# Cross-attention and expert feed-forward block: threshold search that prepares all next candidates, later token lists made ahead of the first expert, gathers spread between scatters

**Profile.** The page is one execution under the profiler, slowest core; times in us unless marked ns, Lnnn a source line. Parts: engine busy times, 40 slices in busy tenths (PEclk is TensorE's granted clock), DMA queues, the critical chain, the costliest instruction groups (busy, mean ns, idle before and its releaser), DMA issues.

```text
span 380.4 us, 8388 instructions
## 1 busy us (share of the span) xinstructions
PE 295.5 (78%) x3049; PEld 179.1 (47%) x3049; DVE 210.8 (55%) x598; ACT 184.8 (49%) x311; POOL 219.0 (58%) x215
## 2 busy tenths in 40 slices
PE   1379998899999999886978889895999999691000
PEld 1246766676767777664433334442744444330000
DVE  2557899999999999993278886980000000000000
ACT  1125876677777777764564444432345445130000
POOL 4515677777777776668211111176477888866661
PEclk9999999999999999999999999988599999896555
DMA  8513111122121111111298000002222333233331
GB/s 232 149 30 89 34 34 60 42 66 62 61 69 59 59 59 52 51 43 46 60 332 162 28 28 28 29 0 57 62 59 43 45 49 36 43 28 28 28 28 14
DMA packets 41476, 23.61 MB, mean 62 GB/s; under 512 B 10216, under 2 KB 39528, under 8 KB 41448
## 3 DMA queue, kind: packets, MB, share of 16 engines
q1 hardware_dynamic: 30536, 15.90, 14.7%
q0 software_dynamic: 5632, 4.33, 8.9%
q10 hardware_dynamic: 5280, 3.01, 2.9%
HBM read 12.09 MB, written 6.42 MB: 49 GB/s over the span
## 4 chain that ended last, share of the span: by engine, by line
DVE 26%; PE 24%; POOL 20%; issue 15%; DMA 5%; ACT 5%; ACTq 2%; DVEq 1%; SPq 0%; POOLq 0%
POOL out L550 12%; POOL Pn L527 8%; DVE mx L601 6%; DVE sums L615 6%; PE psS L869 5%; DVE junk L696 4%; DMA out<-yo,idx 3%; PE psO L880 3%; DVE Pn L607 3%; PE psS L821 2%; PE psJ L1042 2%; PE psJ L994 2%; PE psJ L950 2%; ACT PTs L375 2%; ACTq L333 1%
## 5 line engine op out<-in xcount | busy, mean ns | idle before, releaser
L460 POOL TENSOR_TENSOR Pn<-Pn,rsum 128x1024 f32<-128x1024 f32 x32 | 60.8, 1902 | 43.8 <-DVE rsum L618 43.4
L353 ACT ACTIVATE hT<-psS,bias_c 128x512 f32<-128x512 f32 x64 | 46.6, 728 | 67.2 <-PE psS L869 66.9
L550 POOL DMA_INDIRECT out<-yo,idx x32 | 50.0, 1564 | 18.6 <-DMA out<-yo,idx 10.1
L527 POOL DMA_INDIRECT Pn<-gather_table,idx x32 | 36.5, 1142 | 20.6 <-DVE idx L773 11.6
L794 DVE TENSOR_TENSOR yo<-psT,Pn 128x512 f32<-128x512 f32 x8 | 5.5, 692 | 76.8 <-DMA out<-yo,idx 52.1
L615 DVE TENSOR_REDUCE sums<-Pn 128x16 f32<-128x1024 f32 x32 | 38.4, 1199 | 6.5 <-ACT Pn L380 6.5
L601 DVE TENSOR_REDUCE mx<-psS 128x16 f32<-128x1024 f32 x32 | 38.9, 1216 | 5.4 <-PE psS L821 5.4
L607 DVE TENSOR_TENSOR Pn<-psS,mx 128x1024 f32<-128x1024 f32 x32 | 39.2, 1225 | 2.7
L518 POOL TENSOR_TENSOR yo<-yo,X 128x512 f32<-128x512 f32 x8 | 10.1, 1266 | 52.8 <-ACT yo L369 52.7
L833 PE MATMUL psT<-cst,Pn 128*128 128x128 f32 x256 | 37.9, 280 | 3.3 <-POOL Pn L460 1.5
L375 ACT COPY PTs<-psT 128x512 f32<-128x512 f32 x64 | 35.8, 590 | 7.6 <-PE psT L833 7.5
(11 more groups left out here) (131 smaller groups left out, 468.3 us busy)
## 6 DMA issues: line engine op xcount, KB each, us to landing
Kbd<-KT SPq DMA_DIRECT2D x64, 32.0 KB, 1.8
gather_table<-xh SPq DMA_DIRECT2D x16, 128.0 KB, 1.9
X2T<-x2Ts SPq DMA_DIRECT2D x16, 128.0 KB, 2.1
w<-W SPq DMA_DIRECT2D x1, 2048.0 KB, 9.1
w<-W SPq DMA_DIRECT2D x8, 256.0 KB, 6.7
out<-yo SPq DMA_DIRECT2D x8, 256.0 KB, 2.3
cin<-ctx SPq DMA_DIRECT2D x15, 128.0 KB, 2.3
X<-x ACTq DMA_DIRECT2D x3, 512.0 KB, 8.6
```

Source lines behind the costliest of these rows:

```text
L353: nc.scalar.activation(hT[:, m], psS[:, m], ACT.Gelu_apprx_tanh, bias=bias_c[:, b:b + 1]).then_inc(q["a_h"], 1)
L460: nc.gpsimd.tensor_tensor(pn, pn, rsum[:, pr].unsqueeze(2).to_broadcast([P, H, S]), ALU.mult).then_inc(q["pl_pn"], 1)
L527: pool.indirect_dma_start(out=gx[:, e % NG, i, :], out_offset=None, in_=table[:, :], in_offset=bass.IndirectOffsetOnAxis(ap=idx[:, e, i:i ...
L550: pool.indirect_dma_start(out=out_rows, out_offset=bass.IndirectOffsetOnAxis(ap=idx[:, e, i:i + 1], axis=0), in_=yo[:, e % 2, i, :], in_of ...
```

**Timings so far.**

| | us |
|---|---|
| median of 3 executions | 381.79 (377.09 to 382.4) |
| profiled execution: its time, its span | 382.22, 380.4 |
| TensorE busy | 295.5 (78%) |
| VectorE busy | 210.8 (55%) |
| GpSimd busy | 219.0 (58%) |
| GpSimd, 32 gathers (L527) | 36.5, mean 1142 ns |
| GpSimd, 32 scatters (L550) | 50.0, mean 1564 ns |
| start of the first scatter of experts 0 to 7 | 289.20, 301.82, 314.46, 327.11, 336.87, 346.52, 356.22, 365.71 |
| granted TensorE clock, 196.5 to 244.5 / 244.5 to 274.2 / 274.2 to 289.2 / 289.2 to 332.8 / 332.8 to 380.4 | 1.00 / 0.76 / 0.91 / 0.96 / 0.63 |

**Reference program.**

```python
def ffn(x, ...):                                   # T = 4096, E = 8, capacity = T / E = 512
    probs = softmax(einsum('gsd,de->gse', x, gate))
    flat_probs = probs.transpose(2, 0, 1).reshape(E, T)
    scores, token_idx = top_k(flat_probs, k=capacity)
    tok = x.reshape(T, D)[token_idx]
    h = gelu(einsum('ecd,edh->ech', tok, W1) + b1[:, None, :])
    out_tok = einsum('ech,ehd->ecd', h, W2) + b2[:, None, :]
    routed = zeros.at[token_idx.reshape(-1)].add((out_tok * scores[..., None]).reshape(E * capacity, D))
    return routed + gelu(x @ Ws1 + bs1) @ Ws2 + bs2
x = x + cross_attention(layernorm(x), ctx, mask)
x = x + ffn(layernorm(x))
```

**Modification.** In the search, VectorE now builds all 16 possible next candidates (4 outcomes by 4 next digits) while TensorE sums the counts, picks among them with a product of 16 elements, and reduces straight to the next four candidates: two operations behind the sum in place of three. The masks gtm and eqm are written in order and pr8 is read with a stride, in place of the other way round. TensorE makes part 1 of the lists ahead of gathering in the first expert, and not inside it. The residual of the last two shared blocks (6 and 7) is added by VectorE straight from PSUM; before, ScalarE copied it out and GpSimd added. On GpSimd four experts and a half are gathered ahead of the first scatter, and the rest between scatters in pieces of two or four.

```diff
@@ -46,7 +46,7 @@
 SEARCH = BITS // 2
 NA, NBL = 16, 32
 PARTS = ((0, 2), (2, E))
-GAHEAD = 5
+NBP = NB - 2
 NG = 7
 ROW = D + E
 KG = 48
@@ -143,6 +143,8 @@
         pr8 = sb("pr8", [P, NT, E])
         prT = sb("prT", [P, 2 * P])
         cand = sb("cand", [P, 4], I32)
+        cand2 = sb("cand2", [P, 4, 4], I32)
+        kept2 = sb("kept2", [P, 4, 4])
         cur = sb("cur", [P, 1])
         junk = sb("junk", [P, 3, 2 * P], BF16)
         cnt = sb("cnt", [P, 4], BF16)
@@ -311,7 +313,10 @@
             sp.dma_start(tab_v[:, :, D:ROW], pr8[:]).then_inc(q["p_st"], 16)
 
             for b in range(NB):
-                sp.wait_ge(q["pl_ys"], b + 1)
+                if b < NBP:
+                    sp.wait_ge(q["pl_ys"], b + 1)
+                else:
+                    sp.wait_ge(q["v_ys"], b - NBP + 1)
                 sp.dma_start(out_v[:, NI * b:NI * b + NI, :], yo[:, b % 2]).then_inc(o_st[b % 2], 16)
             for p in range(2):
                 sp.wait_ge(o_st[p], 16 * (NB // 2))
@@ -351,7 +356,7 @@
                     nc.scalar.activation(pe_[:], pe_[:], ACT.Exp).then_inc(q["r_prs"], 1)
                 b = R_BS1 + m if n < NB else R_B1 + NM * (n - NB) + m
                 nc.scalar.activation(hT[:, m], psS[:, m], ACT.Gelu_apprx_tanh, bias=bias_c[:, b:b + 1]).then_inc(q["a_h"], 1)
-                if m == 2 and 0 < n < NB:
+                if m == 2 and 0 < n <= NBP:
                     shared_out(n - 1)
 
             def gathered(e):
@@ -438,7 +443,6 @@
                 if e == 0:
                     y_evac(act, n - 1)
                     gathered(0)
-                    shared_out(n - 1)
                 for m in range(NM):
                     hidden_out(n, m)
                     if m == 2 and 0 <= e < E - 1:
@@ -517,31 +521,18 @@
                 pool.wait_ge(q["a_ys"], b + 1)
                 nc.gpsimd.tensor_tensor(yo[:, b % 2], yo[:, b % 2], X[:, NI * b:NI * b + NI, :], ALU.add).then_inc(q["pl_ys"], 1)
 
-            def gather(e):
-                if e >= NG:
+            def gather(e, i0=0, i1=NI):
+                if e >= NG and i0 == 0:
                     pool.wait_ge(q["v_yo"], e - NG + 1)
 
                 pool.wait_ge(q["l_ld"], 1 if e < PARTS[0][1] else 2)
-                for i in range(NI):
+                for i in range(i0, i1):
                     pool.indirect_dma_start(
                         out=gx[:, e % NG, i, :], out_offset=None, in_=table[:, :],
                         in_offset=bass.IndirectOffsetOnAxis(ap=idx[:, e, i:i + 1], axis=0)).then_inc(g_ld[e % NG], 16)
 
-            for b in range(NB - 2):
-                residual(b)
-            for p in range(2):
-                pool.wait_ge(tab_st[p], 16 * (NU // 2))
-            pool.wait_ge(q["p_st"], 16)
-            gather(0)
-            residual(NB - 2)
-            residual(NB - 1)
-            for e in range(1, GAHEAD):
-                gather(e)
-            for p in range(2):
-                pool.wait_ge(o_st[p], 16 * (NB // 2))
-            for e in range(E):
+            def scatter(e):
 
                 pool.wait_ge(q["v_yo"], e + 1)
                 if e:
@@ -550,8 +541,31 @@
                     pool.indirect_dma_start(
                         out=out_rows, out_offset=bass.IndirectOffsetOnAxis(ap=idx[:, e, i:i + 1], axis=0),
                         in_=yo[:, e % 2, i, :], in_offset=None, compute_op=ALU.add).then_inc(sc_st[e % 2], 16)
-                if e + GAHEAD < E:
-                    gather(e + GAHEAD)
+            for b in range(NBP):
+                residual(b)
+            for p in range(2):
+                pool.wait_ge(tab_st[p], 16 * (NU // 2))
+            pool.wait_ge(q["p_st"], 16)
+            for e in range(4):
+                gather(e)
+            gather(4, 0, 2)
+            for p in range(2):
+                pool.wait_ge(o_st[p], 16 * (NB // 2))
+            scatter(0)
+            gather(4, 2, 4)
+            scatter(1)
+            gather(5)
+            scatter(2)
+            gather(6, 0, 2)
+            scatter(3)
+            gather(6, 2, 4)
+            gather(7, 0, 2)
+            scatter(4)
+            gather(7, 2, 4)
+            for e in range(5, E):
+                scatter(e)
             for p in range(2):
                 pool.wait_ge(sc_st[p], 16 * NI * (E // 2))
 
@@ -697,22 +711,31 @@
                                                       accum_out=cnt[:, j:j + 1])
                     ins.then_inc(q["s_cnt"], 1)
 
-                dve.wait_ge(q["s_tot"], k + 1)
-                nc.vector.scalar_tensor_tensor(out=kept[:], in0=psT[:, 1, 0:4], scalar=float(CAP), in1=cand[:].bitcast(F32),
-                                               op0=ALU.is_ge, op1=ALU.mult).then_inc(q["s_upd"], 1)
-                dve.wait_ge(q["s_upd"], 2 + 3 * k + 1)
-                nc.vector.tensor_reduce(cur[:], kept[:], AX.X, ALU.max).then_inc(q["s_upd"], 1)
-                dve.wait_ge(q["s_upd"], 2 + 3 * k + 2)
                 if k + 1 < SEARCH:
-                    nc.vector.tensor_tensor(cand[:], kb[:, k + 1], cur[:].bitcast(I32).to_broadcast([P, 4]), ALU.bitwise_or).then_inc(q["s_upd"], 1)
+                    nc.vector.tensor_tensor(cand2[:], kb[:, k + 1].unsqueeze(2).to_broadcast([P, 4, 4]),
+                                            cand[:].unsqueeze(1).to_broadcast([P, 4, 4]), ALU.bitwise_or).then_inc(q["s_upd"], 1)
+                    dve.wait_ge(q["s_tot"], k + 1)
+                    dve.wait_ge(q["s_upd"], 2 + 3 * k + 1)
+                    nc.vector.scalar_tensor_tensor(out=kept2[:], in0=psT[:, 1, 0:4].unsqueeze(1).to_broadcast([P, 4, 4]), scalar=float(CAP),
+                                                   in1=cand2[:].bitcast(F32), op0=ALU.is_ge, op1=ALU.mult).then_inc(q["s_upd"], 1)
+                    dve.wait_ge(q["s_upd"], 2 + 3 * k + 2)
+                    nc.vector.tensor_reduce(cand[:].bitcast(F32), kept2[:], AX.X, ALU.max).then_inc(q["s_upd"], 1)
+                else:
+                    dve.wait_ge(q["s_tot"], k + 1)
+                    nc.vector.scalar_tensor_tensor(out=kept[:], in0=psT[:, 1, 0:4], scalar=float(CAP), in1=cand[:].bitcast(F32),
+                                                   op0=ALU.is_ge, op1=ALU.mult).then_inc(q["s_upd"], 1)
+                    dve.wait_ge(q["s_upd"], 2 + 3 * k + 1)
+                    nc.vector.tensor_reduce(cur[:], kept[:], AX.X, ALU.max).then_inc(q["s_upd"], 1)
+                    dve.wait_ge(q["s_upd"], 2 + 3 * k + 2)
 
             nc.vector.tensor_copy(thr_b[:], cur[:].to_broadcast([P, P])).then_inc(q["s_fin"], 1)
             dve.wait_ge(q["t_thr"], 1)
             nc.vector.tensor_copy(thr[:], psT[:, 1, 0:E]).then_inc(q["s_fin"], 1)
             dve.wait_ge(q["s_fin"], 2)
-            tb = thr[:].unsqueeze(1).to_broadcast([P, NT, E])
-            nc.vector.tensor_tensor(gtm[:].rearrange("p e c -> p c e"), pr8[:], tb, ALU.is_gt).then_inc(q["r_m"], 1)
-            nc.vector.tensor_tensor(eqm[:].rearrange("p e c -> p c e"), pr8[:], tb, ALU.is_equal).then_inc(q["r_m"], 1)
+            tb = thr[:].unsqueeze(2).to_broadcast([P, E, NT])
+            pv = pr8[:].rearrange("p c e -> p e c")
+            nc.vector.tensor_tensor(gtm[:], pv, tb, ALU.is_gt).then_inc(q["r_m"], 1)
+            nc.vector.tensor_tensor(eqm[:], pv, tb, ALU.is_equal).then_inc(q["r_m"], 1)
 
             def ranks(name):
 
@@ -773,6 +796,12 @@
                 nc.vector.tensor_scalar(idx[:, e0:e1], psT[:, 1, 0:(e1 - e0) * NI].rearrange("p (e i) -> p e i", i=NI),
                                         float(T // 2), None, ALU.add).then_inc(q["l_ld"], 1)
 
+            def residual(b):
+                dve.wait_ge(q["t_yo"], b + 1)
+                dve.wait_ge(o_st[b % 2], 16 * (b // 2))
+                nc.vector.tensor_tensor(yo[:, b % 2], psT[:, 0].rearrange("p (a d) -> p a d", a=NI), X[:, NI * b:NI * b + NI, :],
+                                        ALU.add).then_inc(q["v_ys"], 1)
             one_hot_low(0)
             one_hot_high(0, 0, NA)
             one_hot_low(1, 0, 10)
@@ -781,8 +810,10 @@
             list_out(0)
             one_hot_low(1, 12, NBL)
             one_hot_high(1, 0, NA)
+            residual(NBP)
             list_parts(1)
             list_out(1)
+            residual(NBP + 1)
 
             for e in range(E):
                 dve.wait_ge(q["t_yo"], NB + e + 1)
@@ -883,7 +914,8 @@
                 pe.wait_ge(q["a_yy"], n + 1)
                 if n == 0:
                     pe.wait_ge(q["a_x2t"], NU)
-                wait(pe, "a_ys", min(n, NB))
+                wait(pe, "a_ys", min(n, NBP))
+                wait(pe, "v_ys", min(n, NB) - NBP)
                 wait(pe, "v_yo", n - NB)
                 for i in range(NI):
                     ins = tr(psT[:, 0, P * i:P * i + P], yT[:, P * i:P * i + P], ident)
@@ -901,7 +933,7 @@
                 if k == 0:
                     pe.wait_ge(q["r_prT"], 1)
                 pe.wait_ge(q["s_cnt"], 3 * (k + 1))
```

(19 more changed lines are left out.)

**Outcome.** Faster: a run takes 4.2% less time than it did.

| | before | after |
|---|---|---|
| median, us | 381.43 (377.09 to 382.4, 4 executions) | 364.42 (363.96 to 365.3, 4 executions) |
| ratio | | 0.9577, 95% interval 0.9512 to 0.9641 |
| span of the profiled execution, us | 380.4 | 363.5 |
| search: first count to thresholds on VectorE | 193.68 to 230.26 | 192.61 to 224.88 |
| first indices / second indices (DVE idx) | 248.89 / 273.76 | 242.69 / 258.65 |

The account below looks back on a forecast made before the run. The prediction took GpSimd's back-to-back gathers and scatters from 274 us as the limit: a first scatter 12 us earlier plus 1 us from the gaps behind it, 13 us off 381.8, gives 368.8 us, range 364 to 374.

Parts of the forecast that it names:

- GpSimd sets the end from its first scatter on: From 274 us GpSimd issues gathers and scatters back to back; earlier stages count only by its first scatter's start, 289.20 us.
- The search gives 3 us: Search: the candidate operation, 0.17 us and a gap, leaves VectorE's chain; most steps become TensorE's; 3 us over 15 steps.
- The masks halve but gain 0.9 us: Masks after the search: 1.30 us for the first should halve, but a TensorE quarter stands there: 0.9 us.
- The first gather's 6.78 us are VectorE's one-hot tables: First gather on GpSimd: it ended as VectorE's tables did, so it starts near 246.2 and ends near 253.
- Early lists and no residuals on GpSimd bring the first scatter to 277: Second indices near 261 instead of 273.76, no wait for two residuals; first scatter near 277, 12 us earlier.
- Two gathers hide in a landing: Gaps between experts' scatters: two gathers, 2.5 us, fit the bare 4.4 us gap; seven gaps 33 instead of 34 us.
- TensorE just keeps up with experts 6 and 7: TensorE gets them near 326 and 339; an expert takes 8 to 12 us, scatters are 11.9 us apart.
- the strongest rival: Late gather halves starve TensorE, its clock stays at half, last three experts some 6 us late: 386 us; slower 0.02.

**Why the prediction was right, and where it missed.**

The time fell by 4.2%, from 381.4 to 364.4 us, where 368.8 (364 to 374) was predicted: inside the range, at its fast end. The main cause: the second token lists come ahead of the first expert, and GpSimd no longer has two residual additions between its gathers. Together they brought the first scatter 8.0 us closer to the first indices, the first token numbers that VectorE writes: 40.31 us before, 32.27 us with both and the gathers left whole. GpSimd issues scatters and gathers almost without a gap from there on, so what moves its first scatter moves the end.

The forecast was a gain of 13 us and the span fell by 16.9. The difference is 1.3 us more in the search, 0.9 us more between first indices and first scatter, 0.5 us more in the steps between scatters, and 1.1 us by which the code ahead of the search, which is unchanged, happened to end earlier in this trace.

1. **GpSimd sets the end from its first scatter on, and all before counts by that start.** Right. The first scatter moved by 15.45 us (289.20 to 273.75) and the span by 16.9. With the old search and masks put back the first scatter came 5.0 us later and the span grew by 6.4 (1.4 of it by the clock, see 7): nothing absorbed it.

2. **The search gives 3 us, because most steps become TensorE's own.** The steps did become TensorE's (1.97 us, and 2.30 us in every fourth, which also turns a block back), but the term was mis-sized: 4.31 us (36.58 to 32.27). Nor do the forecast's own step lengths give 3 us: 2.15 us against three of 2.0 and one of 2.4 is under 1 us over 15 steps. What failed is that the candidate operation was priced at 0.17 us, as most of them were. In every fourth step it took 0.81 us, and the forecast overlooked that line. Before the change it lay always beside GpSimd's residual:

```profile
205.00 0.80 DVE L707 TENSOR_TENSOR cand<-kb,cur 128x4 int32<-128x4 int32 x1
```

```profile
204.52 1.27 POOL L518 TENSOR_TENSOR yo<-yo,X 128x512 f32<-128x512 f32 x1 [8.12 <-ACT yo L369]
```

   It ended as the addition did (205.80 against 205.79). With the old search and that addition cut to 2 columns all candidate operations took 0.16 us and the search was 2.45 us shorter: more than half of the 4.31 us is this collision, and the rest, 1.9 us, is the shorter chain. So the mechanism that the forecast had in mind gave 1.9 us, and one that it did not see made up for that. The new search makes its candidates 0.6 us before the addition starts (201.85 against 202.44), and what then runs beside it is not slowed. The Trainium skill, "SBUF — State Buffer", section "Who interferes with whom", says that a VectorE instruction with two SBUF inputs contends with a GpSimd instruction that reads SBUF, and that one with at most one SBUF input, outside the two-port modes, does not. By that rule, the trace agrees: kb and cur are both in SBUF and took 0.81 us; the product with psT (0.17), the reduction (0.17) and the counts (0.48) ran at their usual length beside the addition.

3. **The masks halve but gain 0.9 us, since a TensorE quarter stands in their place.** Right: 1.30 to 0.62 us for the first, and 0.82 us less from thresholds to first indices.

4. **The first gather's 6.78 us are VectorE's one-hot tables, so it moves with them.** Right, and a rival, a fixed cost of the first indirect transfer, would have moved it in the same way: the traces before and after could not tell them apart. In a kernel where VectorE built those tables only after the first expert's gathers had landed, the first gather took 1.23 us. In all the other traces it ended 1.1 us behind the tables (250.63 against 249.53 after the change). The tables alone do not explain it, though: later gathers that ran beside tables of either kind took 0.94 and 0.95 us, and why only the first is held stays open.

5. **Early lists and no residuals on GpSimd bring the first scatter to 277.** It came at 273.75. The second indices came at 258.65, not 261, which is the longer gain of the search and 1.07 us of scatter ahead of it; the first expert took 14.0 us from its gathering in (258.89) to its scaled output (272.89), near the lower end of the 13 to 17 us counted, as the granted clock was 0.67 up to 264 and 1.00 from there on. What the forecast did not say is that the two moves need each other. With the lists put back inside the first expert, or with the residuals put back on GpSimd, the stretch from first indices to first scatter was 38.59 us, both times. That is 1.7 us less than before, and two gathers fewer stand in it, worth 2.5 us by their spacing of 1.25: by that count either move alone gives nothing (neither was run alone with the gathers left whole). In the one GpSimd waits for the second indices, in the other for the last shared block, which TensorE turns back behind the lists.

6. **Two gathers hide in a landing (the wait until the scatters before have arrived): 1 us.** The seven steps sum to 75.05 us instead of 76.51, so the size is nearly right, but two wrong prices made it. From one expert's first scatter to the next one's, steps with two gathers between them take 10.1 us, those with four 12.6 and bare ones, with none, 9.7: two gathers are not free but cost 0.4 us, and four cost 2.9 us and not 1.0. The forecast set a bare gap of 4.4 us against one of 5.4 us with gathers. In the trace before, 5.4 us is the time from the end of the fourth scatter of a group to the next group; 4.4 us is that from the end of the third, and from the end of the fourth the bare gap is 2.6 us. With whole gathers they summed to 76.52, and the first scatter came 1.2 us later. The pieces were worth 2.7 us in all by the traces.

7. **TensorE just keeps up with experts 6 and 7.** Only just: expert 6's output was ready at 338.64 and its first scatter started at 339.19. The forecast's times were off by the same slip as in 6: it had scatters 11.9 us apart and the two experts arriving near 326 and 339, and they were 10.7 us apart on average and arrived at 318.1 and 330.7. Starved late experts were the mechanism of the strongest rival, and it is real. TensorE was idle for 12.2 us before expert 6 arrived and did the first 4 us of it at a granted clock of 0.50, which delayed no scatter. Before expert 7's last gather landed it was idle for 1.7 us, and its clock held. In four of the six other kernels run, each the changed one with one or two parts altered, that second wait was 2.8 to 3.1 us, the granted clock was down to between 0.50 and 0.59 some 2 to 4 us after its end, and expert 6's scatter came 1.4 us later. In these four the clock had come back sooner during expert 6, so TensorE had finished sooner and waited longer. It costs 1.4 us, far from the 17 us that the rival needed.

**What to carry to other kernels.**

Where an in-order engine sets the end, follow its queue: moving one waited-for item forward gives nothing while a second item in the queue waits for something that the move has pushed back, and here both had to go to gain 8 us. Read the longest of a group of small operations beside its median (0.81 against 0.16 us here) and look at what the neighbouring engine does in that moment. Pieces of work put into a landing wait are nearly free (0.4 us for two gathers here), until they delay the input of the next engine long enough that its clock falls.

**What the runs showed of the hardware.**

- A VectorE operation of 4 elements took 0.81 us beside a GpSimd addition that reads SBUF, and 0.16 us without it; operations with one input in PSUM were not held.
- The first gather issued by GpSimd, while VectorE built f16 tables, took 6.78 us, against 1.23 us with VectorE idle, and ended 1.1 us behind the tables. Later gathers beside such tables took 0.94 and 0.95 us. The Trainium skill, "SBUF — State Buffer", section "SBUF: two separate sides", describes such a hold, GpSimd kept from writing descriptors by a two-port operation of VectorE; the runs agree in that the first gather was long only with VectorE at work beside it, and the three unslowed gathers show that such a table does not hold every gather.
- After 1.7 us without work TensorE's granted clock was still 1.00 (2.4 GHz); in one other kernel it held after 2.1 us too; after 3.1 us it was 0.56 in the next 2 us, near the 1.2 GHz level, and a pair of products took 1.7 us instead of 0.86.
- The same code ahead of the search ended up to 2.4 us apart over the traces of eight kernels, one execution each (191.43 to 193.84 us), so that stages are better compared from event to event than by absolute times.
